# A DLRM tower on one core: ten hot tables instead of eleven, a ring of four one-hots, the MLP over three periods, the gram's two bursts apart

## The chip, the cores and the metric

One Trainium2 chip, one core of it. The metric is the device time of one execution in microseconds (us), from runs on the chip; the profile is one more execution, recorded by the hardware profiler.

## The reference, cut to what matters

```python
e = jnp.stack([tbl_0[ids[:, 0]], ..., tbl_25[ids[:, 25]]], axis=1)   # 2048 x 26 x 128
all_vecs = jnp.concatenate([dense_proj[:, None, :], e], axis=1)      # 2048 x 27 x 128
interactions = jnp.einsum('bnd,bmd->bnm', all_vecs, all_vecs)        # 27 x 27 for each sample
z = jnp.concatenate([dense_proj, interactions[:, rows, cols]], axis=1)   # upper triangle, 351
h = jnp.concatenate([z, r_dense_proj], axis=1)
h = jnp.maximum(h @ W_top1 + b_top1, 0.0)     # 607 -> 512
h = jnp.maximum(h @ W_top2 + b_top2, 0.0)     # 512 -> 256
y = h @ W_top3                                # 256 -> 1
```

All in float32; the batch is 2048. Seven tables have 1000 rows, ten have 1250, eight have 12500 and one has 125000.

## The kernel before, in words

The batch is cut into 8 chunks of 256 samples, each of two tiles of 128 samples. The program runs 16 **periods** T, one for each tile; T even is the first tile of chunk c = T // 2, T odd the second. A period has 13 **slots** (14 in period 0), and every engine's program is written out slot by slot in the same order, so the slot is the unit in which work is placed. Each engine works through its own program strictly in order and waits on semaphores.

Rows come into X (27 vectors of 128 numbers for each sample, three tiles deep) in two ways:

- **Hot tables** (11; 7 in chunk 0). The whole table lies in SBUF, split into a high part and a low part (tab_hi, tab_lo). DVE compares the chunk's ids with row numbers and writes a one-hot (`onehot_piece`), TensorE multiplies it with both parts into ps_hot (`hot_piece`), ACT copies the sum into X (`hot_evac`). A **piece** is at most 4 blocks of 125 rows, so 8 matmuls: a 1000-row table has two pieces of 8, a 1250-row table has three, of 8, 6 and 6. The one-hots lie in a ring of two. SP loads the ids, four tables ahead (`load_ids`).
- **Cold tables**. POOL gathers 128 rows of one table by an indirect DMA, in batches of four into a ring of four (`rows`); TensorE transposes them (`turn`, ps_xt), ACT copies them into X (`turn_evac`). In the steady state a period has 15 gathers.

Then the **gram**: for each sample one 26 by 26 product, in two halves of 128 small matmuls (`gram`, h = 0 and 1). There is one accumulator bank (ps_g), so the second half waits until ACT has copied the first into G (`gram_evac`). SP stores G to DRAM (`store_g`), waits until it has landed, and reads the upper triangle back with 26 small DMAs (`load_z`) into z_raw, turned so that pairs lie on partitions. ACT and DVE split z_raw into z_hi and z_lo (`z_item`), and the **MLP** runs for a whole chunk: four items h1 (12 matmuls each), two items h2 (12 each) and y (4).

Before the change the gram of tile T - 1 stands in slots 1 and 2 of period T, with its store and loads from slot 3 on. The four h1 items of chunk c - 1 stand in the odd period of chunk c, its h2 and y in the even period after. The hot pieces of chunk c + 1 are split in halves, 13 to the odd period of chunk c (slots 0 to 12) and 13 to the even one after it. Behind the last period come the gram of tile 15, the rest of the MLP of chunk 6, the reads of z by SP and ACT (13 DMAs each) and the MLP of chunk 7.

In period 0 ACT waits for two row-number tables from POOL, copies them, issues the loads of all seven first tables and only then makes the first tab_hi. The four other hot tables are loaded in the second half of period 0 and split in period 1 (`LATE_AT`); the MLP's weights are split in period 2.

## Time and profile before

| | |
|---|---|
| runs | 428.47 us median of 3 (427.33 to 432.4) |
| the profiled execution's own time | 430.66 us |
| its span, first to last instruction | 428.9 us |
| busy: TensorE, DVE, ACT, POOL | 83%, 62%, 37%, 57% |
| mean granted clock of TensorE | 0.972 |

Busy time is a share of the span; the rows by which the stages are told apart stand below. A matmul's own duration is longer than the distance to the next one, since matmuls are pipelined: for throughput the distances count.

### The profile page before, as it was taken

To read this page: it belongs to the slowest core of one execution; us is meant where nothing else is said; L and a number is where in the kernel's file an instruction comes from. 1 tells how busy PE (TensorE), PEld (TensorE's weight loads), DVE (VectorE), ACT (ScalarE), POOL (GpSimd) and SP (SyncE) were. 2 spreads that over 40 slices of the span, in tenths; PEclk is the share of its full clock that TensorE was granted. 3 is DMA by queue.
4 is the path that set the end of the run, shared out by engine and by line. 5 is a ranking of instruction groups with operands and counts; after the bars stand their busy time and mean duration, and the time that the engine had idled before them with its cause. 6 is when DMAs were issued, how large, how long until landed. Compare 5 with 4: busy or idle time off the path is not lost.

```text
span 428.9 us, 14618 instructions
## 1 busy us (share of the span) xinstructions
PE 357.5 (83%) x6409; PEld 331.8 (77%) x6409; DVE 266.0 (62%) x307; ACT 159.8 (37%) x297; POOL 244.1 (57%) x256
## 2 busy tenths in 40 slices
PE   1878778779989798989989897987989999978456
PEld 1767667678988698879988796967988888967356
DVE  4688598947759465856758565575648577622112
ACT  2443544514343333414343332323334333434111
POOL 6788777767547472757647572664647574670000
PEclk9989999989999999998999999899999999999959
DMA  7999765344435343344334443252533433322100
GB/s 187 244 238 221 210 194 138 86 118 111 101 88 112 103 103 93 79 116 111 96 88 103 119 102 102 67 110 81 104 93 86 136 93 86 93 60 58 55 6 2
DMA packets 53181, 47.12 MB, mean 110 GB/s; under 512 B 32655, under 2 KB 45087, under 8 KB 53118
## 3 DMA queue, kind: packets, MB, share of 16 engines
q1 hardware_dynamic: 41466, 21.85, 20.9%
q0 software_dynamic: 7936, 16.27, 16.0%
q10 hardware_dynamic: 3716, 8.07, 7.2%
q8 instruction: 51, 0.84, 0.8%
q14 instruction: 12, 0.10, 0.1%
HBM read 39.32 MB, written 6.82 MB: 108 GB/s over the span
## 4 chain that ended last, share of the span: by engine, by line
PE 65%; DVE 13%; issue 10%; POOL 5%; DMA 3%; ACTq 1%; ACT 1%; DVEq 0%; SPq 0%
PE ps_hot L405 31%; DVE onehot L633 11%; PE ps_g L431 11%; PE ps_m L436 6%; PE ps_xt L416 6%; POOL rows L387 5%; PE ps_m L437 5%; PE ps_m L438 5%; DMA rows<-tbl,idx_sb 2%; ACTq L314 1%; PE ps_m L470 1%; DMA z_dram<-G 1%; DVE w_lo L683 1%; ACT G L531 0%; DMA idx_sb<-idx 0%
## 5 line engine op out<-in xcount | busy, mean ns | idle before, releaser
L387 POOL DMA_INDIRECT rows<-tbl,idx_sb x248 | 243.3, 981 | 140.0 <-issue 75.7
L633 DVE TENSOR_TENSOR onehot<-ids_b,ps_row 125x1024 fp32r<-125x1024 int32 (+1 forms) x196 | 220.7, 1140 | 119.2 <-PE ps_hot L405 111.2
L405 PE MATMUL ps_hot<-onehot,tab_hi 125*128 125x256 f32 x728 | 133.7, 304 | 22.5 <-ACT tab_hi L569 9.3
L405 PEld LDWEIGHTS ps_hot<-onehot,tab_hi 125*128 125x128 f32 x728 | 103.6, 197 | 37.9 <-DVE onehot L633 21.4
L405 PE MATMUL ps_hot<-onehot,tab_lo 125*128 125x256 f32 x728 | 123.2, 290 | 1.7 <-DVE tab_lo L688 1.6
L405 PEld LDWEIGHTS ps_hot<-onehot,tab_lo 125*128 125x128 f32 x728 | 104.9, 198 | 2.8 <-DVE tab_lo L688 2.8
L524 ACT COPY X<-ps_xt 128x512 f32<-128x512 f32 (+1 forms) x66 | 43.1, 653 | 75.7 <-PE ps_xt L416 75.1
L431 PE MATMUL ps_g<-X 128*26 128x26 f32 x4096 | 48.6, 192 | 25.7 <-issue 21.9
L431 PEld LDWEIGHTS ps_g<-X 128*26 128x26 f32 x4096 | 41.2, 103 | 31.7 <-issue 23.5
L514 ACT COPY X<-ps_hot 128x256 f32<-128x256 f32 x84 | 58.0, 690 | 19.7 <-PE ps_hot L405 18.9
L531 ACT COPY G<-ps_g 128x416 f32<-128x416 f32 x32 | 16.2, 507 | 91.6 <-PE ps_g L431 91.6
L416 PE MATMUL ps_xt<-ident,rows 128*128 128x128 f32 x248 | 39.3, 278 | 4.5 <-issue 2.6
L436 PE MATMUL ps_m<-z_hi,w_hi 128*128 128x256 f32 (+1 forms) x128 | 39.0, 305 | 4.8 <-issue 4.3
L437 PE MATMUL ps_m<-z_lo,w_hi 128*128 128x256 f32 (+1 forms) x128 | 37.1, 290 | 0.0
L438 PE MATMUL ps_m<-z_hi,w_lo 128*128 128x256 f32 (+1 forms) x128 | 37.1, 290 | 0.0
L416 PEld LDWEIGHTS ps_xt<-ident,rows 128*128 128x128 f32 x248 | 28.5, 141 | 5.6 <-issue 2.8
L436 PEld LDWEIGHTS ps_m<-z_hi,w_hi 128*128 128x128 f32 (+1 forms) x128 | 25.4, 198 | 6.1 <-issue 6.1
L552 ACT ACTIVATE h_hi<-ps_m 128x256 fp32r<-128x256 f32 x32 | 12.3, 385 | 44.4 <-PE ps_m L438 42.7
L437 PEld LDWEIGHTS ps_m<-z_lo,w_hi 128*128 128x128 f32 (+1 forms) x128 | 25.6, 200 | 0.0
L438 PEld LDWEIGHTS ps_m<-z_hi,w_lo 128*128 128x128 f32 (+1 forms) x128 | 25.4, 199 | 0.0
L656 DVE SCALAR_TENSOR_TENSOR h_lo<-ps_m,h_hi 128x256 fp32r<-128x256 f32 x32 | 13.4, 419 | 13.4 <-ACT h_hi L552 13.4
L436 PE MATMUL ps_m<-h_hi,w_hi 128*128 128x256 f32 x64 | 19.6, 306 | 0.0
(40 smaller groups left out, 175.0 us busy)
## 6 DMA issues: line engine op xcount, KB each, us to landing
ids_b<-ids_rows SPq DMA_DIRECT2D x84, 128.0 KB
z_dram<-G SPq DMA_DIRECT2D x16, 416.0 KB, 2.9
rows<-tbl,idx_sb POOLq DMA_INDIRECT x248
tab_raw<-tbl ACTq DMA_DIRECT2D x7, 448.0 KB
tab_raw<-tbl ACTq DMA_DIRECT2D x4, 560.0 KB
dense_x<-dense_t SPq DMA_DIRECT2D x8, 128.0 KB
w_raw<-w_pairs ACTq DMA_DIRECT2D x3, 256.0 KB, 3.9
w_raw<-w ACTq DMA_DIRECT2D x2, 256.0 KB, 3.3
```

The source lines that it names most:

```text
L387: pool.indirect_dma_start(rows[:, k % RS, i, :], None, cold_tables[q], bass.IndirectOffsetOnAxis(ap=idx_sb[:, T, q - Q0:q - Q0 + 1], axis= ...
L405: last = nc.tensor.matmul(acc, w[0:KP, K0[q] + k, :], onehot[0:KP, n % 2, k - k0, :], start=(k == 0 and w is tab_hi), stop=(k == KT[q] - 1 ...
L416: last = nc.tensor.transpose(ps_xt[:, k % 2, i * P:(i + 1) * P], rows[:, k % RS, i, :], ident[:, :])
L431: last = nc.tensor.matmul(ps_g[NQ * j:NQ * j + NM, i * NM:(i + 1) * NM], one[:, 0:NM], one[:, 1:NV], start=True, stop=True)
L436: nc.tensor.matmul(acc, w_hi, x_hi, start=start, stop=False)
L437: nc.tensor.matmul(acc, w_hi, x_lo, start=False, stop=False)
L438: return nc.tensor.matmul(acc, w_lo, x_hi, start=False, stop=stop)
L514: nc.scalar.copy(x_pair(c)[:, :, :, 1 + q], ps_hot[:, TABLE_NO[c, q] % 2, 0:CHUNK].rearrange("p (t s) -> p t s", t=TILES)).then_inc(hot_in ...
L524: nc.scalar.copy(x_tile(T)[:, :, n0:n0 + n], ps_xt[:, k % 2, 0:n * P].rearrange("p (n s) -> p s n", n=n)).then_inc(xt_in_x, 1)
L531: nc.scalar.copy(G[:, :, GG * h:GG * (h + 1)], ps_g[:, 0:GG * NM].rearrange("p (i m) -> p m i", i=GG)).then_inc(gram_in_g, 1)
L633: nc.vector.tensor_tensor(onehot[0:KP, n % 2, 0:k1 - k0, :], ids_b[0:KP, tn % IDS:tn % IDS + 1, :].broadcast_to([KP, k1 - k0, CHUNK]), ps_ ...
L656: nc.vector.scalar_tensor_tensor(h1_lo[:, i, :], bank[:, 0:CHUNK], 0.0, h1_hi[:, i, :], ALU.max, ALU.subtract).then_inc(h1_ready, 1)
```

## The change

Seven edits in one:

1. Table 13 (1250 rows) is no longer hot: 10 hot tables, 16 cold ones.
2. The ring of one-hots has four places; DVE works three pieces ahead.
3. The 23 pieces of a chunk are split 10 to the odd period before (slots 3 to 12) and 13 to its even period (slots 0 to 12).
4. The gram's halves stand in slots 1 and 7 of an even period and 1 and 4 of an odd one. The store follows in slot 8 or 5, the loads of z in slots 9 to 12 (seven each) or from slot 6 on (four each); `z_item` of tile T - 2 in slot 7 or 4.
5. The MLP of a chunk goes over three periods: h1 0 and 1 in the odd period, h1 2 and 3 in the even one after, h2 and y in the next odd one (slots 0, 1, 3). Two h1 items of chunk 6 come behind the last period.
6. The last reads of z: SP 12, ACT 8, POOL 6.
7. At the start ACT issues four table loads before it waits for the row numbers, and the three others one at a time between its next steps. In a slot ACT now copies ps_hot before ps_g; DVE makes tab_lo before the one-hot.

```diff
-            (1, 1250), (4, 1250), (9, 1250), (13, 1250))
+            (1, 1250), (4, 1250), (9, 1250))
...
+OH = 4
...
+SLOTS, FIRST = 13, 3
+def pieces_of(T):
     c, t = divmod(T, TILES)
+    if T == 0:
+        return dict(enumerate(p for p in PIECES if p[0] == 0))
+    mine = [p for p in PIECES if p[0] == c + t]
+    return dict(enumerate(mine[:SLOTS - FIRST], FIRST)) if t else dict(enumerate(mine[SLOTS - FIRST:]))
...
-GRAM_AT = {1: 0, 2: 1}
-Z_LOADS_AT = {3 + i: range(4 * i, min(4 * i + 4, NM)) for i in range(-(-NM // 4))}
-Z_SLOT, DENSE_Z_SLOT, DENSE_SLOT = 4, 1, 9
-MLP_ODD = {6: ("h1", 0), 8: ("h1", 1), 10: ("h1", 2), 12: ("h1", 3)}
-MLP_EVEN = {2: ("h2", 0), 5: ("h2", 1), 8: ("y", 0)}
+GRAM_AT = ({1: 0, 7: 1}, {1: 0, 4: 1})
+Z_LOADS_AT = ({9 + i: range(7 * i, min(7 * i + 7, NM)) for i in range(-(-NM // 7))},
+              {6 + i: range(4 * i, min(4 * i + 4, NM)) for i in range(-(-NM // 4))})
+Z_STORE_AT = (8, 5)
+Z_SLOT, DENSE_Z_SLOT, DENSE_SLOT = (7, 4), 7, 9
+MLP_ODD = {6: (1, "h1", 0), 9: (1, "h1", 1), 0: (2, "h2", 0), 1: (2, "h2", 1), 3: (2, "y", 0)}
+MLP_EVEN = {2: (2, "h1", 2), 5: (2, "h1", 3)}
+TAIL_ACT, TAIL_POOL = tuple(range(1, 16, 2)), tuple(range(20, 26))
+TAIL_SP = tuple(n for n in range(NM) if n not in TAIL_ACT + TAIL_POOL)
...
             store_g(NTILE - 1)
-            for n in range(0, NM, 2):
-                load_z(sp, NTILE - 1, n)
+            for n in TAIL_SP:
+                load_z(sp, NTILE - 1, n, z_loaded[(NTILE - 1) % 2])
...
+            pool.wait_ge(g_stored, 16 * NTILE)
+            for n in TAIL_POOL:
+                load_z(pool, NTILE - 1, n, z_tail_loaded)
...
-                last = nc.tensor.matmul(acc, w[0:KP, K0[q] + k, :], onehot[0:KP, n % 2, k - k0, :],
+                last = nc.tensor.matmul(acc, w[0:KP, K0[q] + k, :], onehot[0:KP, n % OH, k - k0, :],
...
-            for what, i in MLP_ORDER[M1:]:
+            for what, i in MLP_ORDER[2:]:
                 mlp_item(CHUNKS - 2, what, i)
...
+            for q in range(4):
+                load_table(act, q)
             act.wait_ge(iota_ready, 2)
             nc.scalar.copy(ps_row[:, 0:18], row_no_i[:, :]).then_inc(row_no_ready, 1)
-            for q in range(HOT[0]):
-                load_table(act, q)
             hot_hi(0)
+            load_table(act, 4)
             hot_hi(1)
+            load_table(act, 5)
             dense_copy(0)
+            load_table(act, 6)
...
-                if n >= 2:
-                    dve.wait_ge(onehot_used, n - 1)
+                if n >= OH:
+                    dve.wait_ge(onehot_used, n - OH + 1)
...
-                        n = PIECE_NO[pieces[s]] + 2
+                        n = PIECE_NO[pieces[s]] + OH - 1
+                        if T == 0 and pieces[s][2] == 0 and pieces[s][1] + 1 < HOT[0]:
+                            hot_lo(pieces[s][1] + 1)
                         if n < len(PIECES):
                             onehot_piece(n)
-                        if T == 0 and pieces[s][2] == 0 and pieces[s][1] + 1 < HOT[0]:
-                            hot_lo(pieces[s][1] + 1)
```

## Rows read from the trace of the kernel before

**Rows 1.** Busy time by stage: us, engines busy (instructions), clock, DMA share.

```profile
64.60:86.80 22.20, 17.82 (x361) 15.26 (x359) 20.77 (x25) 11.23 (x23) 17.01 (x18) 1.00 0.46 109
86.80:135.50 48.70, 44.77 (x810) 42.19 (x810) 31.22 (x37) 17.12 (x33) 31.06 (x33) 0.96 0.44 104
...
183.50:233.10 49.60, 45.52 (x811) 42.72 (x810) 32.24 (x38) 18.29 (x35) 29.89 (x32) 0.97 0.42 101
...
380.90:394.80 13.90, 10.87 (x322) 10.04 (x322) 1.83 (x4) 4.93 (x10) 3.13 (x4) 1.00 0.22 63
394.80:428.90 34.10, 18.70 (x362) 17.65 (x361) 6.15 (x16) 6.35 (x15) 0.00 (x0) 0.85 0.08 21
```

**Rows 2.** Chain that ended last, periods 7 and 8: start, us, what.

```profile
202.91 0.44 PE ps_xt L416 x4
203.34 0.12 PE ps_m L436
...
208.14 1.92 PE ps_hot L405 x16
...
213.73 1.20 PE ps_g L431 x83
...
221.51 0.97 DVE onehot L633
```

**Rows 3.** Waits over the whole span: us in total, times, longest.

```profile
PE ps_g L431 <- issue: 21.9, 17, 2.3
...
PEld ps_hot L405 <- DVE onehot L633: 21.4, 50, 1.7
```

**Rows 4.** Timeline of period 8: the gram's second half, and its copy.

```profile
217.96 0.80 PE L431 MATMUL ps_g<-X 128*26 128x26 f32 x73 [1.54 <-issue]
...
218.82 0.51 ACT L531 COPY G<-ps_g 128x416 f32<-128x416 f32 x1 [2.20 <-PE ps_g L431]
```

**Rows 5.** DMA queues, whole span: packets, MB, share of 16 engines.

```profile
q8 instruction: 51, 0.84, 0.8%
```

**Rows 6.** DMA queues, 189.5 to 190.6 us alone.

```profile
q8 instruction: 1, 0.02, 5.6%
```

**Rows 7.** Groups by line and form: busy us, mean ns, idle before.

```profile
L633 DVE TENSOR_TENSOR onehot<-ids_b,ps_row 125x1024 fp32r<-125x1024 int32 x140 | 168.3, 1217 | 81.5 <-PE ps_hot L405 73.6 <-DMA ids_b<-ids_rows 6.9 <-issue 0.2
...
L633 DVE TENSOR_TENSOR onehot<-ids_b,ps_row 125x768 fp32r<-125x768 int32 x56 | 53.0, 950 | 37.7 <-PE ps_hot L405 37.7
```

**Rows 8.** Timeline of POOL, 40 to 140 us: three gathers.

```profile
75.84 0.94 POOL L387 DMA_INDIRECT rows<-tbl,idx_sb  x1 [0.30 <-issue]
...
92.91 0.94 POOL L387 DMA_INDIRECT rows<-tbl,idx_sb  x1 [0.30 <-issue]
...
96.71 0.95 POOL L387 DMA_INDIRECT rows<-tbl,idx_sb  x1 [1.61 <-PE ps_xt L416]
```

**Rows 9.** Timeline of SP's DMA issues, period 8.

```profile
219.40 0.33 SPq L337 DMA_DIRECT2D z_dram<-G  x1
222.45 4.89 SPq L314 DMA_DIRECT2D z_raw<-z_dram  x12
227.39 0.39 SPq L324 DMA_DIRECT2D ids_b<-ids_rows  x1
```

**Rows 10.** Timeline of period 14: SP's 26 loads of z.

```profile
368.89 10.11 SPq L314 DMA_DIRECT2D z_raw<-z_dram  x26
```

**Rows 11.** Timeline of the end: last store, ACT's loads, last cast.

```profile
400.51 0.35 SPq L337 DMA_DIRECT2D z_dram<-G  x1
...
403.82 6.25 ACTq L314 DMA_DIRECT2D z_raw<-z_dram  x13
...
411.23 0.51 ACT L539 CAST z_hi<-z_raw 128x384 fp32r<-128x384 f32 x1 [0.28 <-DMA z_raw<-z_dram]
```

**Rows 12.** Busy time around a fall of the clock, columns as in Rows 1.

```profile
189.00:193.00 4.00, 2.34 (x135) 2.04 (x135) 1.22 (x1) 0.47 (x2) 1.01 (x2) 1.00 0.33 94
193.00:212.00 19.00, 18.57 (x143) 18.32 (x142) 13.22 (x14) 7.95 (x16) 12.38 (x14) 0.91 0.43 105
```

More of the change, by code:

```diff
@@ L55 @@
 TABLE_NO = {p: n for n, p in enumerate((c, q) for c in range(CHUNKS) for q in range(HOT[c]))}
-def period_pieces(T):
+SLOTS, FIRST = 13, 3
+def pieces_of(T):
     c, t = divmod(T, TILES)
-    mine = [p for p in PIECES if p[0] == c]
-    after = [p for p in PIECES if p[0] == c + 1]
-    if t == 1:
-        return after[:len(after) // 2]
-    return mine if c == 0 else mine[len(mine) // 2:]
-SLOTS = 13
+    if T == 0:
+        return dict(enumerate(p for p in PIECES if p[0] == 0))
+    mine = [p for p in PIECES if p[0] == c + t]
+    return dict(enumerate(mine[:SLOTS - FIRST], FIRST)) if t else dict(enumerate(mine[SLOTS - FIRST:]))
 def slots(T):
-    return max(SLOTS, len(period_pieces(T)))
+    return max(SLOTS, len(pieces_of(T)))
 def batches(T):
@@ L142, in mlp_at @@
     c, t = divmod(T, TILES)
-    u = c - 1 if t else c - 2
-    what = (MLP_ODD if t else MLP_EVEN).get(s)
-    return (u, *what) if u >= 0 and what else None
+    if s in (MLP_ODD if t else MLP_EVEN):
+        back, what, i = (MLP_ODD if t else MLP_EVEN)[s]
+        return (c - back, what, i) if c >= back else None
+    return None
 def ends_at(T, s):
-    pieces = period_pieces(T)
-    if 0 <= s < len(pieces):
-        c, q, part = pieces[s]
+    if s in pieces_of(T):
+        c, q, part = pieces_of(T)[s]
         if part == len(PARTS[KT[q]]) - 1:
@@ L356, in _ @@
                     if T > 0:
-                        if s == min(Z_LOADS_AT):
+                        if s == Z_STORE_AT[t]:
                             store_g(T - 1)
-                        for n in Z_LOADS_AT.get(s, ()):
-                            load_z(sp, T - 1, n)
+                        for n in Z_LOADS_AT[t].get(s, ()):
+                            load_z(sp, T - 1, n, z_loaded[(T - 1) % 2])
                     if t == 0 and s == slots(T) - 2 and c + 1 < CHUNKS:
@@ L475, in _ @@
             for T in range(NTILE):
-                pieces = period_pieces(T)
+                pieces = pieces_of(T)
                 if T == W_PERIOD + 1:
@@ L480, in _ @@
                 for s in range(slots(T)):
-                    if s < len(pieces):
+                    if s in pieces:
                         hot_piece(*pieces[s])
-                    if T > 0 and s in GRAM_AT:
-                        gram(T - 1, GRAM_AT[s])
+                    if T > 0 and s in GRAM_AT[T % TILES]:
+                        gram(T - 1, GRAM_AT[T % TILES][s])
                     for b in xt_at(T).get(s, ()):
@@ L488, in _ @@
                         mlp_item(*mlp_at(T, s))
-            gram(NTILE - 1, 0)
-            gram(NTILE - 1, 1)
-            for what, i in MLP_ORDER[M1:]:
+            for h in range(GSTEPS):
+                gram(NTILE - 1, h)
+            for what, i in MLP_ORDER[2:]:
                 mlp_item(CHUNKS - 2, what, i)
@@ L535, in z_item @@
                 u = T // TILES
-                act.wait_ge(z_loaded[T % 2], 16 * ZDMAS * (T // 2 + 1))
+                if T < NTILE - 1:
+                    act.wait_ge(z_loaded[T % 2], 16 * ZDMAS * (T // 2 + 1))
+                else:
+                    act.wait_ge(z_loaded[T % 2], 16 * (ZDMAS * (T // 2 + 1) - len(TAIL_POOL)))
+                    act.wait_ge(z_tail_loaded, 16 * len(TAIL_POOL))
                 if u > 0:
@@ L582, in _ @@
                 for s in range(slots(T)):
-                    if T > 0 and s in GRAM_AT:
-                        gram_evac(T - 1, GRAM_AT[s])
                     before = ends_at(T, s - 1) if s > 0 else ends_at(T - 1, slots(T - 1) - 1) if T > 0 else None
@@ L590, in _ @@
                             hot_hi(before[1] + 2)
+                    if T > 0 and s in GRAM_AT[T % TILES]:
+                        gram_evac(T - 1, GRAM_AT[T % TILES][s])
                     for b in xt_at(T).get(s, ()):
@@ L600, in _ @@
                         w_item(W_AT[s])
-                    if s == Z_SLOT and T > 1:
+                    if s == Z_SLOT[t] and T > 1:
                         z_item(T - 2)
@@ L608, in _ @@
                         mlp_item(*mlp_at(T, s))
-            gram_evac(NTILE - 1, 0)
-            gram_evac(NTILE - 1, 1)
+            for h in range(GSTEPS):
+                gram_evac(NTILE - 1, h)
+            mlp_item(CHUNKS - 2, "h1", 2)
+            mlp_item(CHUNKS - 2, "h1", 3)
             z_item(NTILE - 2)
@@ L613, in _ @@
             act.wait_ge(g_stored, 16 * NTILE)
-            for n in range(1, NM, 2):
-                load_z(act, NTILE - 1, n)
+            for n in TAIL_ACT:
+                load_z(act, NTILE - 1, n, z_loaded[(NTILE - 1) % 2])
             for what, i in MLP_ORDER[M1:]:
@@ L699, in _ @@
             hot_lo(0)
+            onehot_piece(2)
             for T in range(NTILE):
                 c, t = divmod(T, TILES)
-                pieces = period_pieces(T)
+                pieces = pieces_of(T)
                 if T == W_PERIOD:
@@ L723, in _ @@
                         w_item(W_AT[s - 1])
-                    if s - 1 == Z_SLOT and T > 1:
+                    if s - 1 == Z_SLOT[t] and T > 1:
                         z_item(T - 2)
```

20 lines of the change are left out of this document (10 added, 10 removed).

## The prediction, made blind

> **What bounds the kernel now.** I read the busy time by stage first: periods 3 to 14 are six equal chunks (the second of them and its neighbours take 48 to 50 us each), and in a chunk TensorE is busy for 45.5 of 49.6 us while no other engine passes 33 [rows 1]. The reader should see that the end is set by TensorE, but that a busy share of pipelined matmuls says nothing of the rate. So the chain of waits comes next, for the distances at full clock: 16 hot matmuls in 1.92 us, so 0.12 each; 0.12 for an MLP matmul; four transposes in 0.44, 0.11 each; a gram half in 1.20 [rows 2]. A chunk now has 192 hot matmuls, 30 transposes, four gram halves and 76 MLP matmuls (six items of 12 and the four of y): 23.0 + 3.3 + 4.8 + 9.1 = 40.2 us. The other 9.4 of 49.6 us are stalls. Two kinds are named. In the gram TensorE waits "for issue", 21.9 us in 17 stops [rows 3], 1.54 us in the middle of one half [rows 4]. And it waits for one-hots in 50 places, 21.4 us [rows 3], as in the chain, where a 0.97 us one-hot stands between two hot pieces [rows 2]: with two places in the ring DVE may start a piece only when TensorE has finished the one two before it.
>
> The start is different. POOL's gathers follow each other without a wait on any engine up to the one at 92.91 us, the 67th; the first wait on a transpose follows at 96.71 [rows 8].
>
> **The change part by part.**
>
> *Work.* Without table 13 a chunk loses 20 hot matmuls (2.4 us) and gets two transposes (0.2): 38.0 us of TensorE. DVE loses three one-hots, 1.22 + 2 x 0.95 = 3.1 us [rows 7], all beside TensorE. POOL gets two gathers a chunk: 32 at 1.25 us (0.95 and 0.30 of issue, [rows 8]) are 40.0 us. That is a floor close by.
>
> *Ring of four.* The named waits go: over the 13 pieces of an even period DVE needs 7 x 1.22 + 6 x 0.95 = 14.2 us of some 18, and three pieces ahead carry it over the dense stretch. I leave 1.2 us a chunk for what remains of short refills after waits.
>
> *The two halves apart.* One gap comes in each period, in the second half nearly always. The instruction queue moves 51 packets of 16 KB [rows 5], one of them in the 1.1 us just ahead of the restart in period 7 [rows 6, 12]; for the program's 6409 matmuls that is one packet for 126, nearly a half. So I read the gap as a wait for the next block of instructions: a half alone eats a block in 1.2 us. In period 8 the restart at 217.96 comes 126 matmuls behind the middle of half 0, near 214.3, so a block took 3.7 us [rows 2, 4]. After the change 36 other matmuls (4.3 us) lie between the halves in an odd period and 76 (9 us) in an even one, so the gaps go. Where the halves stay together, behind the last period, one stays.
>
> The Trainium skill speaks against this: "Runtime: NRT & Kernel Launch", section "Instruction fetch mechanics", says that each engine streams its instructions in 16 KiB blocks of 256 by itself, fetching the next while it executes the current one, and that crossing a boundary is mostly hidden. The block size agrees with the queue's row [rows 5]; the hiding doesn't, if the gap is what I take it for. By the row the gaps go; by the rule they have another cause and stay, which is the first rival below.
>
> *The z of the odd tile gets a short path.* This is the price of the move. Its gram ends in slot 7 of the even period, and h1 0, in slot 6 of the odd one after, needs it. Before, a whole period lay between. The path: 0.6 us from the burst's end at 218.8 over the copy to the store, 3.05 until the first load [rows 4, 9], 26 loads in 10.1 [rows 10] with two id loads and the dense load of about 0.4 each among them (1.2, [rows 9]), 1.2 from the last issue to the cast (403.82 + 6.25 to 411.23), then cast and subtraction at 0.5 each [rows 11] and 0.3 for hops: 17.5 us. TensorE's work in that stretch: 64 hot matmuls, 28 of h2 and y, two gram halves, 16 transposes, 7.7 + 3.4 + 2.4 + 1.8 = 15.3 us. It must wait some 2 us there, ACT stands at its z_item in slot 4 meanwhile (queued behind it: one turn copy and one hot copy, hidden under h1 0; hot pieces wait for the hot copy two tables later), and DVE has four pieces in stock. Stalls in this stretch cost nothing more, as the wait takes them in: the gram's half 0 in slot 1 waits there for ACT's two copies, as only h2 0 lies ahead of it. So a chunk is 17.5 + (38.0 - 15.3) + 1.2 = 41.4 us.
>
> *Clock.* The granted clock is full in most chunks and 0.96 or 0.97 in some [rows 1]. One fall to the lower level takes 9% off 19 us, 1.7 us, after 4 us in which TensorE was busy for 2.3 [rows 12]. The new wait of 2 us may cause such falls; nothing before shows how often. Bounds: none, or one a chunk (1.7). I take half: 0.8. A chunk is then **42.2 us**, over POOL's 40.0.
>
> *Start.* POOL sets it still. Gathers in periods 0 to 4 are now 19, 19, 16, 16, 16. The 54th, the end of period 2, starts at 75.84, so period 2 ends near 79 instead of 86.8 [rows 1, 8]. The 86th follows the 67th by 19 x 1.25: 92.91 + 23.8 = 116.7, and 0.95, a landing like that of a store (3) and a turn (0.4) make 121 for the end of period 4, instead of 135.5. TensorE has some 35 us of work for periods 3 and 4 without h2 and y, so it keeps up. The other edits of the start (four tables first, order of the one-hots, 0.6 MB less to load) lie under POOL's line; I count nothing for them, and allow 3 us either way for gathers that go faster or slower beside other DMAs.
>
> *Five chunks.* Periods 5 to 14: 5 x 42.2 = 211, instead of 245.4 (380.9 - 135.5).
>
> *Last period and tail.* 13.9 + 34.1 = 48.0 before [rows 1]. The z of tile 13 now ends inside period 15, which has no hot pieces: ready 17.5 - 1.2 (no ids left) - 4.7 (TensorE behind the gram in period 14) = 11.6 us into it, its last load issued at 9.2. SP then stores tile 14 (ready about 10.2), waits 3.05 and loads for 10.1: it is free at 23.4, when gram 15 is done as well. Before, the last store came at 400.51, 19.6 us into the period [rows 11]. That is +3.8. The two h1 items moved behind the end fill a stall that TensorE has there anyway. Last reads: ACT's 13 took 6.25; SP's 12 now take 12 x 0.39 = 4.7, ACT's 8 some 3.9. POOL's six have no row: between 6 x 0.30 (issue gap alone) and 6 x 1.25 (the gather), 1.8 to 7.5; the gather is the only DMA of POOL in the trace, so 7.5: +1.2 against 6.25, and -1.6 if POOL is quick. Together 53.0, with 50 as the other end.
>
> *Sum.* 121 + 211 + 53 = 385 us of span; 1.8 lie around it (430.66 - 428.9): 386.8. The profiled execution was 0.5% over the median (430.66 to 428.47), so the median is **385 us**.
>
> **The rivals.**
>
> *The gaps are not fetches*, but come with the second half itself, say from its wait for ACT's copy. Then the even period keeps its 1.5 us [rows 4], and the odd one's gap is mostly covered by the wait for z: 2 us a chunk, +10: 395. For it: the gap lies in the second half, behind that wait. The rule of the Trainium skill above would have it so too. Against: the transfer in the gap, the one gap in each period, and that a chunk's 810 matmuls [rows 1] are 6.4 blocks of 126, so that a fetch's place in the half must wander, as the restarts do.
>
> *POOL becomes the bound.* If SP's loads go out faster than I count, or TensorE's falls of the clock stay away, a chunk meets 40.0: 5 x 2.2 less, and a tail at its short end, 371. For it: POOL keeps four batches ahead and needs no one else. Against: the path of z doesn't hang on POOL.
>
> *The path of z is longer.* The store's landing, the id loads' waits on DVE and the loads' mean are one period's values. Three us more make a chunk 45.2: 403 with the same again in period 15.
>
> *Slower than before.* The same path, if each of the 26 loads takes what the issue of them by ACT took on average, 0.48 (6.25 / 13), and twice that while 7 stand in one slot among ids and gathers: 25 us, a chunk of 57, some 460 in all. It is slower from 51 a chunk, a load of 0.73 us, on. For it: SP's queue then has two stores, 52 loads and ten ids in every chunk, in order. Against: 26 loads ran in 10.1 us beside gathers [rows 10], and all of SP's issues, 2 x 3.4 + 52 x 0.39 + 11 x 0.4, are 31 us of 42.
>
> *The ring or the spreading does nothing*, since DVE waits for ids: no wait of this kind shows after the start, and it would cost the 21.4 us of [rows 3] at most: below 406.
>
> **How the numbers follow.** Forecast (375 to 391) 0.50; gaps stay 0.15; POOL bound 0.12; path longer 0.13; ring without effect 0.04; slower 0.03; about no change from something unseen 0.03. The likeliest gives 385. The range leaves out the slow end and part of "path longer": 370 to 402; start and POOL's tail loads (together +-5) lie inside. A change within 2% could not be told from none here (427.33 to 432.4 in three runs): faster by more means under 420, which all cases but the last two give: 0.94; within 0.03; slower 0.03.
>
> **What would show it.** The page's wait of PE ps_g for issue falls from 21.9 to under 6 us, those of its weight loads for one-hots from 21.4 to under 7. In each odd period h1 0 follows a wait for z_lo of 1 to 3 us, and ACT z_hi waits for the loads. POOL is busy and issuing without a wait to about 120 us, and waits for transposes only after that, and little. Period 5 starts at 121, period 15 at 332. In the tail six POOL DMAs end last. Wrong would make it: chunks of 44 or more with no wait at z, a clock of 0.5 in most odd periods, or gaps that stay in the halves.

## The result, and the profile after

The changed kernel takes 406.68 us (median of four executions, 400.68 to 411.23) where the kernel before takes 429.97: a ratio of 0.938 (95% interval 0.923 to 0.953). Faster was right; 385 us was not, nor the range to 402. The ratio leaves out two of the four executions as disturbed. A second set of four (the run "again" below) gave 404.80, 404.08 to 408.96. The profile after is of the shortest execution of the first set, 400.68 us, so a second profile, of 404.08, stands beside it in this table. A period starts with its first matmul.

| us | forecast | after | again |
|---|---|---|---|
| period 5 starts | 121 | 126.3 | 125.7 |
| five chunks, periods 5 to 14 | 211 (42.2 each) | 218.0 (43.6) | 221.4 (44.3) |
| last period and tail | 53.0 | 54.7 | 55.1 |
| span | 385 | 398.9 | 402.3 |

Against the forecast's span of 385 us the second profile is 17.3 us over: 4.7 of them lie before period 5, 10.4 in the five chunks and 2.1 behind them.

Busy time by stage of the kernel after, columns as in [rows 1]: periods 3 and 4 together, the chunk of periods 7 and 8, period 15, the tail.

```profile
85.10:126.30 41.20, 38.87 (x765) 37.47 (x765) 26.18 (x30) 15.57 (x30) 31.14 (x34) 0.92 0.47 114
168.90:211.30 42.40, 41.07 (x796) 39.34 (x794) 29.34 (x35) 18.04 (x34) 32.03 (x35) 1.00 0.47 117
344.20:363.50 19.30, 13.48 (x327) 12.35 (x325) 2.41 (x6) 6.96 (x13) 5.11 (x6) 0.91 0.26 62
363.50:398.90 35.40, 24.15 (x385) 22.91 (x385) 6.57 (x17) 6.74 (x16) 3.49 (x6) 0.81 0.08 20
```

The five chunks lost 27 us, 5.5 each (245.4 to 218.0); periods 3 and 4 lost 7.5 [rows 1]. Period 15 grew from 13.9 to 19.3 and the tail from 34.1 to 35.4. TensorE is busy for 41.07 of 42.4 us where 38.0 of work were counted: three microseconds stand inside the busy time, where a view of shares can't show them.

Waits over the whole span: of the weight loads in the gram before, then of the kernel after, to set against [rows 3].

```profile
PEld ps_g L431 <- issue: 23.5, 28, 2.3
```

```profile
PEld ps_g L440 <- issue: 20.1, 57, 2.3
...
ACT z_hi L552 <- DMA z_raw<-z_dram: 9.9, 6, 3.1
...
PE ps_g L440 <- issue: 8.6, 9, 2.1
PEld ps_hot L414 <- DVE onehot L651: 2.8, 7, 0.6
```

The ring did what it says: 21.4 us of weight loads' waits for one-hots are 2.8. The matmuls' wait for issue in the gram fell from 21.9 to 8.6 us, in 9 stops for 17. But the gram's weight loads wait for issue 57 times, 20.1 us in all; before it was 23.5 us in only 28 stops. So the long stops went and short ones came, two in nearly each half. The timeline of one half in period 8, with the two gathers beside it:

```profile
193.37 0.94 POOL L393 DMA_INDIRECT rows<-tbl,idx_sb  x1 [0.30 <-issue]
...
193.77 1.29 PEld L440 LDWEIGHTS ps_g<-X 128*26 128x26 f32 x114
...
194.62 0.94 POOL L393 DMA_INDIRECT rows<-tbl,idx_sb  x1 [0.30 <-issue]
195.33 0.24 PEld L440 LDWEIGHTS ps_g<-X 128*26 128x26 f32 x14 [0.27 <-issue]
```

A half with no stop takes 1.20 us [rows 2, 4]; this one takes 1.84. Single matmuls place the stops: steps of 0.22 and 0.35 us between two starts (0.0085 otherwise), at 194.54 and 194.99, that is 1.17 us after the start of the first gather and 0.37 after that of the second. Over the halves of tiles 4 to 15, 46 such stops lie in the 21 halves that run beside gathers, at 0.36 or 1.14 us (medians) after a gather's start, and none in the three halves without one.

GpSimd starts a gather every 1.25 us while it has work, so 1.14 us after one gather is 0.1 us ahead of the next, and the trace of before tells which of the two the second stop belongs to. In its even periods from 4 to 14 the last gather of a batch starts 0.5 us ahead of the first half, and no other follows. Here is period 8:

```profile
213.16 0.94 POOL L387 DMA_INDIRECT rows<-tbl,idx_sb  x1 [0.30 <-issue]
...
213.66 1.27 PE L431 MATMUL ps_g<-X 128*26 128x26 f32 x128
```

All six of these halves run through without a stop, also 1.14 us after that gather's start. In period 1 of the kernel after, on the other hand, a gather at 48.33 us follows its predecessor by 2.29 us, and a stop begins 0.11 us ahead of it. So both stops belong to one gather: one begins some 0.1 us ahead of its start and one 0.36 us behind it (the expectations below count both from the same gather, as 0.36 and 1.14 us). In the trace of before all stops of this size lie in the seven halves of tiles 4 to 15 beside which gathers followed each other, but for one step of 0.44 us at a block's end.

The path of z in the odd period comes next. SP's issues in periods 8 and 9 with the cast at the end (against [rows 9, 10]), and two of the waits at h1 0, each with its cast.

```profile
207.35 0.33 SPq L343 DMA_DIRECT2D z_dram<-G  x1
210.15 0.33 SPq L330 DMA_DIRECT2D ids_b<-ids_rows  x1
210.53 8.64 SPq L320 DMA_DIRECT2D z_raw<-z_dram  x21
219.21 1.17 SPq L337 DMA_DIRECT2D dense_x<-dense_t  x1
220.43 0.43 SPq L330 DMA_DIRECT2D ids_b<-ids_rows  x1
220.90 1.91 SPq L320 DMA_DIRECT2D z_raw<-z_dram  x5
...
224.29 0.51 ACT L552 CAST z_hi<-z_raw 128x384 fp32r<-128x384 f32 x1 [1.98 <-DMA z_raw<-z_dram]
225.47 0.19 PEld L445 LDWEIGHTS ps_m<-z_hi,w_hi 128*128 128x128 f32 x1 [1.37 <-issue]
...
313.66 0.51 ACT L552 CAST z_hi<-z_raw 128x384 fp32r<-128x384 f32 x1 [3.13 <-DMA z_raw<-z_dram]
314.84 0.19 PEld L445 LDWEIGHTS ps_m<-z_hi,w_hi 128*128 128x128 f32 x1 [2.80 <-issue]
```

The half ended at 206.51 and h1 0 began at 225.50: 19.0 us. The page calls the wait of h1 0 "issue"; z_lo's end, 0.07 us ahead of it, says what it was. In periods 5, 7, 9, 11 and 13 the wait, counted from the start of one matmul to the start of the next, is 0, 0.7, 1.5, 0 and 2.9 us, 1.0 on average.

### The profile page after: what moved, and what is told of

It is laid out like the page before. It is cut to its first block and busy times, and to the rows that moved or that the text cites. A ratio compares the mean times of both kernels' runs of the same rounds, so it can differ in the third digit from the quotient of the medians.

```text
span 398.9 us, 14340 instructions
## 1 busy us (share of the span) xinstructions
PE 342.2 (86%) x6283; PEld 322.8 (81%) x6283; DVE 244.7 (61%) x285; ACT 156.8 (39%) x289; POOL 261.5 (66%) x276
## 5 line engine op out<-in xcount | busy, mean ns | idle before, releaser
L393 POOL DMA_INDIRECT rows<-tbl,idx_sb x262 | 257.1, 981 | 92.0 <-issue 75.2
L651 DVE TENSOR_TENSOR onehot<-ids_b,ps_row 125x1024 fp32r<-125x1024 int32 (+1 forms) x175 | 194.3, 1150 | 29.2 <-DMA ids_b<-ids_rows 15.9
L414 PE MATMUL ps_hot<-onehot,tab_hi 125*128 125x256 f32 x658 | 118.2, 301 | 10.1 <-DVE onehot L651 9.2
L414 PE MATMUL ps_hot<-onehot,tab_lo 125*128 125x256 f32 x658 | 111.0, 290 | 1.9 <-DVE tab_lo L706 1.9
L414 PEld LDWEIGHTS ps_hot<-onehot,tab_hi 125*128 125x128 f32 x658 | 94.7, 199 | 12.7 <-issue 8.8
L414 PEld LDWEIGHTS ps_hot<-onehot,tab_lo 125*128 125x128 f32 x658 | 94.5, 198 | 2.9 <-DVE tab_lo L706 2.8
L440 PE MATMUL ps_g<-X 128*26 128x26 f32 x4096 | 57.5, 194 | 17.6 <-issue 8.6
L440 PEld LDWEIGHTS ps_g<-X 128*26 128x26 f32 x4096 | 47.0, 105 | 28.9 <-issue 20.1
L523 ACT COPY X<-ps_hot 128x256 f32<-128x256 f32 x77 | 53.4, 694 | 12.2 <-PE ps_hot L414 11.8
L425 PE MATMUL ps_xt<-ident,rows 128*128 128x128 f32 x262 | 42.2, 285 | 11.3 <-DMA rows<-tbl,idx_sb 11.3
L674 DVE SCALAR_TENSOR_TENSOR h_lo<-ps_m,h_hi 128x256 fp32r<-128x256 f32 x32 | 13.6, 425 | 42.2 <-ACT h_hi L565 42.1
L659 DVE TENSOR_TENSOR z_lo<-z_raw,z_hi 128x384 fp32r<-128x384 f32 x16 | 8.9, 557 | 32.1 <-ACT z_hi L552 32.1
L565 ACT ACTIVATE h_hi<-ps_m 128x256 fp32r<-128x256 f32 x32 | 12.3, 385 | 40.2 <-PE ps_m L447 40.2
L446 PEld LDWEIGHTS ps_m<-z_lo,w_hi 128*128 128x128 f32 (+1 forms) x128 | 27.3, 213 | 0.0
```

The costliest lines, as they stand in the source:

```text
L393: pool.indirect_dma_start(rows[:, k % RS, i, :], None, cold_tables[q], bass.IndirectOffsetOnAxis(ap=idx_sb[:, T, q - Q0:q - Q0 + 1], axis= ...
L414: last = nc.tensor.matmul(acc, w[0:KP, K0[q] + k, :], onehot[0:KP, n % OH, k - k0, :], start=(k == 0 and w is tab_hi), stop=(k == KT[q] - ...
L425: last = nc.tensor.transpose(ps_xt[:, k % 2, i * P:(i + 1) * P], rows[:, k % RS, i, :], ident[:, :])
L440: last = nc.tensor.matmul(ps_g[NQ * j:NQ * j + NM, i * NM:(i + 1) * NM], one[:, 0:NM], one[:, 1:NV], start=True, stop=True)
L446: nc.tensor.matmul(acc, w_hi, x_lo, start=False, stop=False)
L523: nc.scalar.copy(x_pair(c)[:, :, :, 1 + q], ps_hot[:, TABLE_NO[c, q] % 2, 0:CHUNK].rearrange("p (t s) -> p t s", t=TILES)).then_inc(hot_in ...
```

## Experiments

My first theory after the result had three parts. A gather on GpSimd stops TensorE's supply of instructions twice for some 0.27 us, which short matmuls can't cover, so that a half takes 1.7 to 2.4 us and not 1.2. The long stops are instruction fetches. And the path of z is late beside all that. Rivals: the one-hots of the longer ring make the short stops, or the gathers' own pace sets a chunk. In the table a chunk is a fifth of the time from tile 4's first half to tile 14's.

| run | median us | ratio to before, 95% | chunk | span profiled |
|---|---|---|---|---|
| again (the change) | 404.80 | 0.945 (0.937 to 0.953) | 44.3 | 402.3 |
| adjacent | 410.06 | 0.955 (0.948 to 0.963) | 45.8 | 407.9 |
| few | 394.47 and 402.57 (the profiled one) | | 43.8 | 399.9 |
| ring2 | 418.26 | | 46.5 | 414.8 |
| start | 407.26 | 0.939 (0.933 to 0.946) | 45.4 | 406.0 |
| early | 387.73 | 0.898 (0.893 to 0.902) | 42.1 | 387.6 |
| early_few | 375.66 | 0.870 (0.865 to 0.876) | 39.8 | 373.9 |
| early_mix4 | 393.27 | 0.909 (0.902 to 0.916) | 42.4 | 391.5 |
| early_mix2 | 387.33 | 0.897 (0.891 to 0.903) | 41.8 | 385.6 |
| early_pad64 | 385.94 | 0.897 (0.893 to 0.902) | 42.0 | 386.1 |
| best | 385.69 | 0.898 (0.893 to 0.904) | 41.8 | 382.5 |
| weights | 409.62 | 0.951 (0.946 to 0.955) | 45.8 | 409.8 |
| best2 | 386.58 | 0.897 (0.892 to 0.903) | 42.0 | 384.3 |

**again**: the changed kernel, unaltered.

> The changed kernel itself, unaltered, for what differs from one execution to the next (spans of 398.9, 405.6, 407.7 and 404.2 us so far, at mean granted clocks of 0.957, 0.953, 0.941 and 0.945). Theory: the work is the same each time and the clock is what differs; span times mean clock lies within 382 to 386 us again, and an execution of 404 us or more shows stretches at half clock between 126 and 344 us, where the first profile has none. Rival: the z loads or the gathers land later in some executions; then a longer execution has the same clock in that stretch and more waiting of TensorE for z_lo (5.1 us over five odd periods in the first profile). Whatever the time, each gram half that lies beside gathers takes 1.7 to 2.4 us and not 1.2, with stops of about 0.27 us at 0.36 and 1.14 us after the start of a gather.

Span times mean clock is 385.0 us in the profiled execution (402.3 x 0.957), 384.5 to 388.4 in the others, 381.7 in the first profile: nearer together than the spans, not the same. In the stretch from 126 to 344 the first profile has the full clock throughout; this one has a fall. Busy time around it:

```profile
126.00:300.00 174.00, 165.42 (x3168) 157.41 (x3168) 117.54 (x137) 71.83 (x136) 127.55 (x135) 1.00 0.46 114
...
310.00:316.70 6.70, 2.85 (x23) 2.67 (x24) 1.02 (x2) 2.07 (x4) 5.05 (x6) 1.00 0.58 166
316.70:320.20 3.50, 3.50 (x19) 3.50 (x19) 2.22 (x3) 0.97 (x3) 0.00 (x0) 0.51 0.36 90
```

Both theories hold part of it. z came later here: h1 0 waited 4.1 us in period 13 (2.9 in the first profile). Just behind it the granted clock is 0.51, the lower level, and 19 matmuls take 3.5 us instead of 2.3. Period 13 takes 27.3 us against 24.7.

**adjacent**: the two halves in neighbouring slots again.

```
-GRAM_AT = ({1: 0, 7: 1}, {1: 0, 4: 1})
-Z_STORE_AT = (8, 5)
+GRAM_AT = ({1: 0, 2: 1}, {1: 0, 2: 1})
+Z_STORE_AT = (3, 3)    # and the reads of z from slot 3, four a slot
```

> The gram's two halves in slots 1 and 2 of every period again, store and reads of z from slot 3 on as before; ten tables, ring of four, MLP over three periods and the rest of the change stay. If the stops over 1 us in the second half are waits for the next instruction block, which a half on its own eats faster than it comes, they come back: about 1.5 us a period, 15 stops, some 20 us of the wait of ps_g for issue; the wait for z before h1 0 (1.0 us a chunk) goes; a chunk takes 43.6 + 3.0 - 1.0 = 45.6 us and the whole some 10 us more than the changed kernel. If the spreading did nothing for them (they hang on something else that the change took away, the ring or the tables), a chunk is 42.6 us and the whole 5 us shorter. In either case the small stops of 0.27 us stay in the halves beside gathers.

```profile
PE ps_g L439 <- issue: 24.8, 18, 2.2
```

The long stops are back, 24.8 us in 18 for 7.5 in 10 ("again"), 0.7 to 2.3 us in the second half of each period from 4 to 14; the wait at h1 0 is gone before period 15. A chunk of 45.8 was expected at 45.6. The whole is 5.3 us over the change and not 10: the last period and tail are 5.4 us shorter, half of it because period 15 waits 1.4 us for z and not 4.

**ring2**: two places in the ring.

```
-OH = 4
+OH = 2     # and VectorE two pieces ahead, as before
```

> The changed kernel with two places in the ring of one-hots, as before. If one-hots cause the small stops in the gram, its halves get shorter where VectorE stands (1.2 to 1.4 us in even periods). If gathers cause them, the halves stay at 1.7 to 2.4. In both cases the weight loads' waits for one-hots come back, from 2.8 to near the 21 us of before, part of it hidden in the waits for z: a chunk of 46 us, the whole 12 us more than the changed kernel; below 5 us more the ring was worth little and DVE's pace or the z path hides it.

```profile
PEld ps_hot L414 <- DVE onehot L651: 26.4, 42, 1.6
...
PEld ps_g L440 <- issue: 19.0, 54, 2.6
```

The ring is worth some 10 us: the executions lie between 412.19 and 420.11 us, those of the change between 404.08 and 408.96 ("again"). The short stops are nearly as many as with the longer ring (54 waits for 56 in "again"): one-hots running further ahead don't make them.

**few**: from period 5 on each batch keeps only its first gather, so that a chunk has 8 of its 32.

```
+def gathers(T, b):
+    return 1 if T >= 5 else len(batches(T)[b])
...
-                    for i, q in enumerate(ranks):
+                    for i, q in enumerate(ranks[:gathers(T, b)]):
```

> The changed kernel with one gather in each batch of three or four left out of nothing but its first table from period 5 on (the other tables' rows are whatever the buffer held, so the output is not the model's): 8 gathers a chunk in place of 32, every other instruction as it was. Theory: the small stops in the gram come from the gathers on GpSimd; then nearly all halves from period 5 on take 1.2 to 1.4 us in place of 1.95, a chunk loses about 3 us and takes 40.5. Rival: they come from VectorE's one-hots, which the ring of four lets run beside the gram; then the halves keep 1.7 to 2.4 us and a chunk 43 or more. A further one: the instruction stream alone; same numbers as this rival. If gathers were what bounds a chunk (40.0 of 43.6 us), it could also fall below 40.

Waits over the span, then h1 0 of period 7 and one half of period 8, then busy time from period 5 to 14 (columns as in [rows 1]):

```profile
ACT z_hi L556 <- DMA z_raw<-z_dram: 19.4, 8, 4.5
...
PEld ps_g L444 <- issue: 11.2, 15, 2.3
```

```profile
182.02 0.55 PE L449 MATMUL ps_m<-z_hi,w_hi 128*128 128x256 f32 x1 [3.40 <-issue]
...
206.74 1.27 PE L444 MATMUL ps_g<-X 128*26 128x26 f32 x128
```

```profile
126.50:345.50 219.00, 203.06 (x3962) 198.05 (x3960) 145.99 (x169) 90.01 (x170) 38.84 (x40) 0.96 0.28 74
```

That the gathers make the short stops is shown: 57 waits of the gram's weight loads are 15, and from period 5 to 15 all halves but four take 1.19 to 1.28 us (three of the four meet a block's end). Yet a chunk takes 43.8 us in this profile, where 40.5 was expected. TensorE waits longer at h1 0, 3.7, 2.6 and 4.1 us in periods 7, 9 and 13, and the clock falls in periods 7, 10 and 13: a granted clock of 0.96 over 219 us is some 8.8 us, 1.8 a chunk, where the first profile of the change had none. So the gathers' pace isn't the bound either: three quarters of them are gone. But the profile is of the longer of two executions that lie 8.1 us apart, and the shorter one, 394.47 us, left no trace. It is 10.3 us under the change ("again"), so that leaving out gathers gave nothing while the path was late is not shown.

**early**: the odd tile's second half three slots sooner, so that the path of z begins sooner.

```
-GRAM_AT = ({1: 0, 7: 1}, {1: 0, 4: 1})
-Z_LOADS_AT = ({9 + i: range(7 * i, ...      # cut here
-Z_STORE_AT = (8, 5)
+GRAM_AT = ({1: 0, 4: 1}, {1: 0, 4: 1})
+Z_LOADS_AT = ({6 + i: range(7 * i, ...      # cut here
+Z_STORE_AT = (5, 5)
```

> The changed kernel with the odd tile's second gram half in slot 4 of the even period in place of slot 7, its store in slot 5 and its reads from slot 6 on: the path of z (18.9 us from the end of the half to h1 0 in the changed kernel) begins some 5.7 us of TensorE work earlier, nothing else moves. Theory: TensorE no longer waits for z_lo ahead of h1 0 (5.0 to 6.7 us over five odd periods before), and with the waits go the falls of the clock that follow the long ones; a chunk takes 42.6 us with no fall between 126 and 344, the whole 396 to 400 in every execution. Rival: the waits move to the next thing (gathers' 40.0 a chunk, or one-hots); a chunk of 43.4 or more and no change. The stops of 0.27 us beside gathers stay in either case.

```profile
126.00:336.70 210.70, 204.38 (x3964) 195.93 (x3962) 145.87 (x169) 89.46 (x170) 157.81 (x167) 1.00 0.47 117
...
336.70:351.50 14.80, 11.86 (x329) 10.75 (x328) 2.40 (x6) 6.87 (x13) 5.68 (x6) 1.00 0.26 70
351.50:387.60 36.10, 24.00 (x385) 22.78 (x385) 6.55 (x17) 6.74 (x16) 3.49 (x6) 0.78 0.10 22
```

```profile
PEld ps_g L440 <- issue: 16.1, 53, 2.3
...
PE ps_g L440 <- issue: 5.2, 6, 2.2
...
ACT z_hi L552 <- DMA z_raw<-z_dram: 0.6, 1, 0.6
```

Seventeen microseconds from moving one half (404.80 to 387.73), more than I expected. h1 0 waits for z in no period before the last, the clock stays full to 354 us, a chunk takes 42.1 us. Period 15 takes 14.8 us (19.3 in the change): there the wait is 1.4 us for 4.2. The short stops are still there, 53 waits for 56. By the two profiles (402.3 to 387.6) 10.8 of 14.7 us lie in the five chunks and 4.2 behind them. Some two us of that are not the path: moving the half also moved the block ends, and the gram's wait for issue is 5.2 us in 6 stops for 7.5 in 10.

**early_few**: the earlier half, and from period 5 on the gathers left out as in few.

> The kernel with the earlier second half, and from period 5 on only the first table's gather of each batch (8 a chunk in place of 32; the other rows are what the buffer held, so the output is not the model's). Leaving out gathers alone gave halves of 1.20 us and yet chunks of 43.8, with waits for z_lo of up to 4.1 us and three falls of the clock. Theory: the stops in the gram and the path of z stand side by side, what one gives the other takes; with both gone a chunk is TensorE's work alone, 38.0 + 1.2 to 2.2 for refills and a fetch: 39.2 to 40.2 us, and no falls between 126 and 344. Rival: the falls come with the kernel's pattern of bursts whatever the waits; then chunks stay between 42 and 44 with falls in them.

```profile
124.90:323.90 199.00, 194.68 (x3964) 190.55 (x3962) 145.56 (x169) 90.55 (x170) 39.55 (x40) 1.00 0.33 82
```

39.8 us a chunk, as expected, and 2.3 less than in early (42.1), both at full clock. Over the whole time, leaving out gathers gives 12.1 us with the path early (387.73 to 375.66) and 10.3 or 2.2 with the path late (404.80 to one or the other execution of few). That one cost hides the other is therefore not shown; the two may simply add up.

**early_mix4, early_mix2**: each half in four bursts of 32 matmuls, or two of 64, between the matmuls of a hot piece.

```
...
+            def tick():      # called after each hot matmul
+                since[0] += 1
+                if bursts and since[0] % every[0] == 0:
+                    bursts.pop(0)()
...
```

> The kernel with the earlier second half, and each gram half but tile 15's cut in four bursts of 32 matmuls, which stand between the matmuls of the hot piece of the same slot (in slot 1 of the odd period, of the second h2 item). If a gather stops TensorE's supply of instructions, the stops hide behind the hot matmuls' 0.12 us each, and so do the fetches; eight to sixteen turns between the two kinds cost some 0.09 each: a half with its hot piece takes 0.96 + 1.2 + 0.4 = 2.6 us in place of 2.9 to 3.3, a chunk 41.2 to 42.0, the whole 3 to 7 us less than with the earlier half alone. If a gather stops the array itself or its operands, the stops stay and the turns come on top: +1.5 us a chunk, the whole 6 us more.

```profile
152.61 0.41 PE L455 MATMUL ps_g<-X 128*26 128x26 f32 x32
152.96 0.50 PE L422 MATMUL ps_hot<-onehot,tab_hi 125*128 125x256 f32 x2
153.38 0.41 PE L455 MATMUL ps_g<-X 128*26 128x26 f32 x32
```

By the starts a burst takes 0.35 us and two hot matmuls between bursts 0.42, where two in a row take 0.24 [rows 2]. No stop is left inside a burst (the gram's weight loads wait for issue 8 times in the whole span, for 53), though the gathers go on as before. That fits a stop ahead of the array, covered by the longer matmuls; where it sits no run shows. But 4 x 0.35 + 4 x 0.18 is 2.1 us, no less than a half with its two stops. The chunk is 42.4 and not 41.2 to 42.0, and the whole is 5.5 us longer than early, where 3 to 7 less was expected; 3.1 of it come before period 5 (129.1 for 126.0).

> The kernel with the earlier second half, each gram half but tile 15's in two bursts of 64 matmuls among the matmuls of the hot piece of its slot. In four bursts of 32 no stop was left inside a burst, but each turn to hot matmuls and back cost about 0.2 us over the matmuls themselves, and a chunk took as long or longer. With two bursts there is one turn more per half (0.3 us with the drain of the burst) against two stops of 0.27: the first stop in an unbroken half comes after 41 matmuls at the earliest, mostly after 50 to 70, so most bursts of 64 should have none. Theory: a chunk of 41.0 to 41.8 us, the whole 2 to 5 us less than with the earlier half alone. Rival: each burst still meets one stop; a chunk of 42.5 or more.

There are 12 waits for 53, and a chunk takes 41.8 us for 42.1; the whole can't be told from early's.

**early_pad64**: 64 transposes of one column at the head of TensorE's program, where it waits.

```
+            for _ in range(64):
+                nc.tensor.transpose(ps_xt[0:1, 1, 0:P], ident[:, 0:1], ident[:, :])
```

> The kernel with the earlier second half, and 64 transposes of one column at the head of TensorE's program, where it waits some 8 us for the first table anyway: 128 more instructions, nothing else. Theory: the stops over 0.45 us in the gram come where a 16 KB block of 256 instructions ends, if TensorE has run through that block in less than the 3.7 us that the next one takes; the padding moves every such place by 64 matmuls. In the kernel without it they stand 124, 124, 125, 123 and 123 matmuls into periods 8, 9, 11 and the last two halves. With it those of periods 8, 9 and 11 and of the last but one half go, the last half's comes near its 59th matmul, and new ones of 1 to 2 us come near the 117th to 128th of halves 1 in period 2, 1 in 12, 1 in 13, 0 in 14 and 0 in 15, with a few short ones in the hot pieces right behind a half: 11 in all, 15 us where there were some 6, so 5 to 9 us more for work that does nothing. Rival: a stop belongs to what its half waits for or writes; then they stay where they are and the time is the same within 2 us.

The last two halves in early, then in early_pad64, then in best (16 transposes, below):

```profile
351.48 1.21 PE L440 MATMUL ps_g<-X 128*26 128x26 f32 x123 [0.94 <-ACT X L533]
354.91 0.30 PE L440 MATMUL ps_g<-X 128*26 128x26 f32 x5 [2.22 <-issue]
355.81 1.69 PE L440 MATMUL ps_g<-X 128*26 128x26 f32 x123 [0.60 <-ACT G L540]
358.36 0.30 PE L440 MATMUL ps_g<-X 128*26 128x26 f32 x5 [0.86 <-issue]
```

```profile
352.62 1.26 PE L441 MATMUL ps_g<-X 128*26 128x26 f32 x128 [0.94 <-ACT X L536]
354.49 0.68 PE L441 MATMUL ps_g<-X 128*26 128x26 f32 x59 [0.61 <-ACT G L543]
```

```profile
347.42 1.07 PE L441 MATMUL ps_g<-X 128*26 128x26 f32 x107 [0.94 <-ACT X L536]
351.04 0.38 PE L441 MATMUL ps_g<-X 128*26 128x26 f32 x21 [2.54 <-issue]
352.02 1.50 PE L441 MATMUL ps_g<-X 128*26 128x26 f32 x107 [0.60 <-ACT G L543]
354.76 0.49 PE L441 MATMUL ps_g<-X 128*26 128x26 f32 x21 [1.25 <-issue]
```

The place is settled: 123 and 123 become none and 59 with 64 transposes, 107 and 107 with 16. The five named stops went or moved as said, and new ones of 0.8 to 1.5 us came in three of the five named halves (those of periods 2, 13 and 15). In the other two none over 0.45 us came. The two stops in a row in early are 128 matmuls apart, with their weight loads 256 instructions. What failed is the size: not 5 to 9 us more but the same time. Where a crossing can cost time I can place, and how much it costs I cannot.

**start**: the head of ScalarE's program as before.

```
+            act.wait_ge(iota_ready, 2)
+            nc.scalar.copy(ps_row[:, 0:18], row_no_i[:, :]) ...
             for q in range(HOT[0]): load_table(act, q)
             hot_hi(0); hot_hi(1); dense_copy(0)
```

> The changed kernel with ScalarE's head as before: iota copy first, then the seven table loads together, then the first two casts and the dense copy. Theory: in the changed kernel four table loads are ahead of the indices on the DMA engines, so that the first gather starts at 4.3 to 4.7 us and not at 2.73, and all of GpSimd's line is later by that; undone, the first gather is back near 2.7, the 54th at 77 and not 79, period 5 starts about 2 us earlier (124 and not 126) and the whole is 2 us shorter. Rival: TensorE sets the start with its waits for tables and one-hots; then period 1 starts no earlier than 39.4 to 39.8, or later, and the whole is the same or up to 3 us longer.

First gather of the change, then of this run:

```profile
4.69 1.18 POOL L393 DMA_INDIRECT rows<-tbl,idx_sb  x1 [3.04 <-DMA idx_sb<-idx]
```

```profile
2.78 1.18 POOL L393 DMA_INDIRECT rows<-tbl,idx_sb  x1 [1.13 <-DMA idx_sb<-idx]
```

As expected up to period 5, which starts at 124.5; the 54th gather starts at 77.2 and not 79.1. The whole is no shorter: its chunks take 45.4 us, with waits of 3.4 us at h1 0 in periods 7 and 13 and falls of the clock in periods 5 and 7.

**weights, best, best2**: what is late at the start, and the parts together.

```
-                if T == W_PERIOD + 1:
-                    pe.wait_ge(w_ready, W_ITEMS)
+                    if i == 0 and u == 0:      # in mlp_item, h1
+                        pe.wait_ge(w_ready, W_ITEMS)
```

This is what it moves, the first gram half of period 3 in "again":

```profile
85.46 2.25 PE L440 MATMUL ps_g<-X 128*26 128x26 f32 x128 [3.18 <-DVE w_lo L701]
```

> The changed kernel, with TensorE's wait for the weights' low parts (DVE's six w_lo) moved from the start of period 3 to the first h1 item, in slot 6 of it. In every kernel with ten tables TensorE has turned period 2's last batch at 81.7 to 82.0 us and then stands 3.2 us for w_lo, though the gram that follows doesn't use the weights. Theory: this wait took the place of the wait for gathers there; moved, period 3's first gram half starts 3 us earlier (82 to 82.5), the wait is gone or under 0.5 us at h1, and period 5 starts at 122.5 to 124 in place of 125.7 to 126.3, where gathers (the 86th begins at 119 to 119.5) hold the end of period 4 again; the whole 2 to 3 us less, 402 to 403. Rival: the end of period 4 is the gathers' already; period 5 starts at 125.5 or later and nothing is gained.

Period 5 starts at 125.1: the rival. The wait is gone, but the half meets a block's end (1.8 us) and h1 0 of period 3 waits 1.8 us for z. The chunks behind it took 45.8, with four falls; why more than in "again" stays open.

> The earlier second half, ScalarE's head as before the change, and 16 transposes of one column at the head of TensorE's program, which move the block ends by 16 matmuls. By the runs so far: the head gives 1.8 us (period 5 at 124.2 in place of 126.0), the moved block ends 1 to 2 us (the stop of 2.4 in the last but one half goes, those of periods 8, 9 and 11 shrink), chunks 41.8 to 42.1: a span of 383 to 385 us, a time of 384 to 387. If the head's gain is lost again in period 3, where TensorE waits for weights, only the second part is left: 386 to 388.

> The earlier second half, ScalarE's head as before the change, and the wait for the weights at the first h1 item, with no padding. The head gives 1.8 us and the wait 2 to 3 by the same theory, and both move the same line: period 5 at 121 to 122.5, chunks of 42.1, a span of 381 to 383, a time of 382 to 385. If gathers hold period 4 anyway, 385 to 387.

Best: 385.69; the stop of 2.4 us did not go, it moved to the 107th matmul. Best2: 386.58, with period 5 at 124.1 for 121 to 122.5; the head's 1.8 us is in it and the moved wait adds nothing. Neither can be told from early. The 17 executions of early, early_pad64, best and best2 lie between 383.7 and 389.4 us, the 16 of the kernels with the late path (the change twice, start, weights) between 400.7 and 412.5. The earlier half is the version to keep, 10% under the kernel before.

## Why the prediction was wrong, step by step

*The path of z.* The failing step is "The z of the odd tile gets a short path", as a term mis-sized and as a sum made too simply. I had 17.5 us; periods 5 to 13 show 18.9 on average (18.0 to 20.3) in the first profile and 19.2 in the second. In period 9: 0.8 to the store (0.6 counted), 3.2 to the first load with an id load ahead (3.05), 12.3 for the loads (11.3: the dense load took 1.17 and not 0.4), 1.5 to the cast (1.2), 1.2 behind it (1.3). The waits, 0 to 2.9 us, are 1.0 on average, where I had named some 2; the second profile has 1.3. By my own sum, path plus the rest of the chunk, the excess is all in the path: 18.9 for 17.5, while the rest is 24.7 us as counted (22.7 + 1.2 + 0.8 for the clock), though with stops beside gathers in the clock's place. What I did not see is how much hangs on the waits: TensorE's own work in that stretch was 17.3 to 19.0 us with its stops and fetches (path less wait), not 15.3, so path and work were nearly level, and any delay of a z load went straight into the chunk. Period 15 has the same path with 4 us of waiting: 19.3 us where 17.7 was summed. Early gives the size: 17 us, some two of them block ends that moved.

*The gram half at 1.20 us.* Wrong for each half that runs beside gathers: 1.7 to 2.4 us, some 2.8 us a chunk over the 4.8 counted. The two sizes hid each other: half the excess lies in the path's stretch, where it shortens the wait. The row for 1.20 came from the even periods' first half, beside which no gather started; in the same trace halves with gathers took 1.7 to 2.0. I took the clean row for all.

*The halves apart.* Right in kind: adjacent brings the long stops back, and the block's end is where they lie. With z on time in both, early takes 42.1 us a chunk and adjacent 45.8, of which some 1 us is the clock, which fell three times behind such stops. But the wait of the gram's matmuls for issue fell to 8.6 us and not under 6. One was to stay behind the last period; in the first profile five over 1 us stayed in the gram, in periods 3, 5 and 11 and two in the last tile. Of 50 blocks that is few. So the rule of the Trainium skill that I set against the row ("Runtime: NRT & Kernel Launch", "Instruction fetch mechanics": the crossing is mostly hidden) holds for the program as a whole and not for a half that eats a block alone, as the stops show that moved from the 123rd matmul to the 107th and the 59th.

*The ring.* Right: 21.4 to 2.8 us, and some 10 us of the time by ring2.

*Clock.* I put 0.8 a chunk. None came in the first profile from 126 to 344 us and one of some 1.5 us in the second, so it was too much for these. Falls did come behind the wait at z, as feared: two of the three in few, one of the two in start, two of the four in weights. The others, and all three in adjacent, stand behind other stops of 1.4 to 2.1 us, in adjacent at block ends, which I had not counted as a cause.

*Start.* 121 was 126. GpSimd sets it no further than period 2, at whose end TensorE already stands for the weights, 3.2 us in "again" and 1.5 in the first profile. Of the 3.3 us by which the 54th gather is late, 1.9 are the head of ScalarE's program, which I had counted at nothing. From period 3 on TensorE sets the pace: 41 us for periods 3 and 4 where I had put 35; the granted clock of 0.92 there is 3.3 us of it, and I had put none. In period 4 it works through, 19.6 us without a wait for gathers (11.6 hot, 3.6 gram, 3.0 MLP, 1.4 turns). The wait for weights was an open end of mine; moved, it was replaced by others.

*Tail.* 54.7 for 53.0. Period 15 is 5.4 us longer than before (3.8 counted), the last tile's halves 7.4 us instead of 5.1 with two fetches and not one. From the gram's end to the last cast it is 10.7 us for 11.4: GpSimd's six loads were quick, 0.58 us each from 374.88 on, and ScalarE's were last, not GpSimd's as I had said.

*Profile and median.* I took the median half a per cent under the profiled execution; it was 1.5% over. The rival nearest to the result, "the path of z is longer", gave 403 at a chance of 0.13. That early's chunk is 42.1, next to the 42.2 of the likeliest case, is luck: it has no wait for z and no fall of the clock, which I had counted, and the stops beside gathers, 2.3 us, which I had not.

## What to carry to other kernels

Take the duration of a step from the row whose neighbours will be its neighbours after the change, not from the cleanest one: what ran beside it is part of its price. Where a path and the work that hides it come out within 10% of each other, the time is neither, and small delays of either come on top; look for the edit that moves the start of the path, which here cost nothing and gave 17 us. And one profile of a kernel whose executions lie 2% apart doesn't say what a part of it is worth: few's chunk of 43.8 us looked like no gain, while 1.8 of it was the clock and the other execution was 8 us shorter.

## What the runs showed of the hardware

Each gather on GpSimd came with two stops of some 0.27 us in TensorE's stream of short matmuls, one beginning about 0.1 us ahead of the gather's start and one 0.36 us behind it. They were seen in halves of 26-column matmuls at 0.0085 us a start; bursts of 32 between hot matmuls of 0.12 us passed without one. What the gather and the stream share no run shows.

A block's end cost up to 2.7 us where the block before it was run through in one to two microseconds, and 16 or 64 idle transposes at the head of the program moved the two in the last tile by as many matmuls.

In the change ("again") a wait of 4.1 us ahead of h1 0 was followed by a granted clock of 0.51 for 3.4 us; waits of 2.9 and 3.5 us were followed by a fall in some executions and not in others. Each of the 13 falls in periods 5 to 14 of the runs above began within about a microsecond of the end of a stop of TensorE of 1.4 to 4.1 us; the other profiles of the changed kernel and its variants, all those with the earlier half among them, show the full clock there.
